# A graph layer on one core: the border of counted nodes at 740, nine slot blocks, a quarter of the row masks on ScalarE

## The chip, the cores and the metric

One NeuronCore of one Trainium2 chip runs the whole program. The metric is device time in microseconds of that core, the median of several executions; lower is better. Engines are called by their short names: PE is TensorE, DVE is VectorE, ACT is ScalarE, POOL is GpSimd, SP is the queue that only issues transfers.

## The reference, cut to what matters

3125 nodes with 256 features, 100,000 edges sorted by target node, two edge types. The targets are drawn as 3125 times the square of a uniform number, so low node numbers have far more edges than high ones.

```python
f = layernorm(x)
msgs[e] = relu(relu(f[src[e]] @ W_r.T + b_r) @ W_r.T + b_r)   # r = edge type of e
agg = segment_sum(msgs, dst)                                   # per target node
gates = agg @ W_ih.T + b_ih + b_hh                             # i, g, o are used
h = sigmoid(o) * tanh(sigmoid(i) * tanh(g))
x = x + (relu(relu(h @ W1.T + b1) @ W2.T + b2) @ W3.T + b3)
n = layernorm(x)
w = n @ wr + br   # of the 3125 nodes the 1561 highest are selected
x = x + n + where(selected, (gelu(n @ f1 + fb1) @ f2 + fb2) * w, 0)
```

## The kernel before, in words

**Messages.** A message depends on the source node and the edge type alone, so the kernel makes a table of 2 x 25 blocks of 128 rows once (`T` in SBUF and `message_table` in memory, a high and a low half in 16 bits). This is the first stage.

**Two ways to sum.** The sorted edges are cut into 782 tiles of 128. The nodes below the border `HOT * P` = 768 have many edges each and are *counted*: for each of the first `TH` = 393 tiles DVE makes a row mask `oh_row` (128 x 128, which row of its block the source is; `rows`, L1645 to 1653) and a key mask `oh_key` (128 x 50k, which of k slots and 50 blocks; `key`, L1634 to 1643), and PE multiplies them (`count`, L1283 to 1309) into a table of counts. A *window* is a run of m tiles that share k slots (at most 10); ACT copies its k x 50 columns of counts out of one of four banks (`evict`, L1001 to 1018). 128 slots make a slot block; each of the `NK` = 10 blocks is multiplied with the whole message table (`dense`: 50 matmuls in 12 pieces). `windows` (L99 to 120) chooses m and k so that the sum of k + 1 is least, and spreads what is left of `NK * P` over the last windows. The first slot block is full after tile 136.

The tiles from `COLD` = 382 on, 400 of them, are *gathered*: POOL issues one indirect DMA per tile (L941) into a ring of eight quads of four tiles, and PE adds them up with a one-hot mask from DVE (`visit`, L1318 to 1339, and `mask`). POOL waits before quad q until PE has done with quad q-8 (L935), and pauses at the quads listed in `PAUSES` (L930 to 934) until the quad before has landed. Spans of at most 128 nodes end in one of 16 sums (`close`).

**The rest** runs over seven supers (four blocks of nodes each, the last ones three and two): `aggT`, `gates`, `W1`, `W2`, `W3`, the second layer norm, `F1` (the hidden layer) and `down`. `aggT` of a super needs all spans of its nodes. Super 4 needs the gather up to tile 710, super 5 up to tile 759, super 6 all. The border's blocks 4 and 5 have a step of their own (`fifth`).

**The order of the work.** Every engine runs its own list in order. The list of PE comes from a planner (`schedule`, L591 to 668): it lets a counting tile start each 0.36 us at the earliest, takes 0.24 us a tile, 1.0 a dense piece, 1.25 a gathered tile and 3.0 a pause, and puts a visit in front of the next step where that quad and five more have landed by its own clock, or where nothing else is ready. A span's last visit is put off until its sum is free (`blocked`). None of this looks at the chip: once the list stands, PE waits at a visit for that quad, whatever else is ready.

The lists of DVE and ACT are sorted by the planner's times (`other_orders`, L672 to 732); `rows` stand up to four quads ahead of their tiles (`RR` = 4), keys 16 tiles.

Of the kernel before, what the change touches and what calls it, by code (L numbers as in the profile page):

```python
# [16 lines left out]
P = 128  # L17
# [6 lines left out]
def build(nc, x, src, dst, rel, w_rel_t, b_rel_col, b_rel_row, w_ih_t, b_ih_col, b_hh_col, w1_t, b1_col, w2_t, b2_col,  # L24
# [14 lines left out]
    NSEL = max(1, int(0.5 * N)) - 1  # L39
    W = 2 * D  # L40
    HOT = 6
    A = 2 * NB
    CENTER = NB * P // 2
    OR = 6
    RR = 4
    KR, MORE_KEYS = 9, 7
    KEYS_ON = KR + MORE_KEYS
    NK = 10
    WIDE = 10
    KEYS = WIDE * A  # L50
    BITS = 4
# [33 lines left out]
    def end_tile(b):  # L85
        return reach((b + 1) * P)[1]

    TH = end_tile(HOT - 1)
    COLD = first_tile(HOT)
    NQ = -(-(TE - COLD) // 4)  # L90
    FIRST_BURSTS, LATER_BURST = 14, 7
    PAUSES = [4 * i for i in range(1, FIRST_BURSTS + 1)]
# [8 lines left out]
    def windows():  # L101

        best = {TH: (0.0, 0, 0)}
        for t in range(TH - 1, -1, -1):
            ways = []
            for m in range(1, min(16, TH - t) + 1):
                k = slots_for(t, m)
                if k <= WIDE:
                    ways.append((best[t + m][0] + k + 1.0, m, k))
            best[t] = min(ways)  # L110
        made, t = [], 0
        while t < TH:
            made.append((t, best[t][1], best[t][2]))
            t += best[t][1]
        spare = NK * P - sum(k for _, _, k in made)
        assert spare >= 0
        for j in range(len(made) - 1, -1, -1):
            more = min(spare, WIDE - made[j][2])
            made[j] = (made[j][0], made[j][1], made[j][2] + more)
            spare -= more  # L120
        assert spare == 0
        return made
# [25 lines left out]
    def spans():  # L148


        made, t = [], COLD
        for s in range(NS):
            end = REACH[min(N, (start_of(s) + blocks(s)) * P)][1]
            while t < end:
                base = max(HOT * P, min(n for n in range(N) if t < REACH[n + 1][1]))
                z = max(z for z in range(t + 1, end + 1) if max(n for n in range(N) if z - 1 >= REACH[n][0]) < base + P)
                if 0 < end - z < 5:
                    z = t + (end - t + 1) // 2
                made.append((base, t, z))
                t = z  # L160
        return made
# [16 lines left out]

    def spans_in(s):
        return [w for w in range(NG) if first_super(w) <= s <= last_super(w)]  # L180
    assert all(0 < own(w) <= P for w in range(NG)) and GW[0][0] == HOT * P and GW[-1][0] + P >= N

    def lowest(t):
        if t < TH:
# [1 line left out]
        return GW[span_of(t)][0] if t < TE else 0  # L186

    def highest_hot(t):
        return P * (max(b for b in range(HOT) if t >= first_tile(b)) + 1)

    def highest(t):
        if t < COLD:
# [72 lines left out]
    with ExitStack() as ctx:  # L265
# [37 lines left out]
            return G.rearrange("p g n -> p (g n)")[:, 0:HC * n].rearrange("p (c n) -> p c n", c=HC) if s == NS - 1 else hT  # L303

        def counts(k):
            half = half_a if k % 2 == 0 else half_b
            return half[:, 0:P * A // 2].bitcast(F16).rearrange("p (n a) -> p n a", a=A)
        low_t = half_a[:, 0:TW]
        high_t = half_a[:, TW:2 * TW]
# [42 lines left out]
        agg_ring = sb("agg_ring", [P, AB, D])  # L352

        WR = sb("WR", [P, 2, KC, D])
        more_sums = sb("more_sums", [P, NK - 4 - (HOT - RING0), D])

        def slot_sums(k):
            if k < 4:
# [3 lines left out]
        sums_of += [WR[:, r, k, :] for r in range(2) for k in range(KC)]  # L362
        sums_of += [more_sums[:, i, :] for i in range(4)]
        sums_of += [agg_ring[:, i, :] for i in range(HOT - RING0)]
        assert len(sums_of) == AB + 8 and NK - 4 - (HOT - RING0) == 4

        def agg(w):
            return sums_of[w % (AB + 8)]
# [98 lines left out]
        stored = [sem(f"stored{i}") for i in range(2)]  # L467
        lists_ready = sem("lists_ready")
        keys_made = sem("keys_made")
        rows_made = sem("rows_made")  # L470
        counted = sem("counted")
        placed = sem("placed")
        chosen_ready = sem("chosen_ready")
# [194 lines left out]

        vector_steps, scalar_steps, gather_steps = [], [], []

        def other_orders():


# [11 lines left out]
            for t in range(TH):  # L685
                wait_at = place[("tile", t - t % 2)]
                vector.append((ahead(wait_at, 8.0, ("tile", t - KEYS_ON) if t >= KEYS_ON else None), 1, ("key", t)))
                if t % 4 == 0:
                    q = t // 4
                    i = place[("tile", max(0, t - 1))]  # L690
                    free = ("tile", 4 * (q - RR) + 3) if q >= RR else None
                    vector.append((ahead(i, 6.0, free), 0, ("rows", q)))
            for n in range(len(CHUNKS)):
                i = place[("chunk", max(0, n - 1))]
                vector.append((ahead(i, 5.0, ("chunk", n - OR) if n >= OR else None), 2, ("mask", n)))
# [250 lines left out]
        def _(act):  # L946
# [14 lines left out]
            def turn(s):  # L961
                for c in range(KC):
                    b = big("featT", s, c)
                    n = blocks(s) * P
                    nc.scalar.activation(fT[:, c, 0:n], b[:, 0:n], ACT.Copy).then_inc(big_free, 1)  # L965

            roots(1, 0, blocks(0))
            turn(0)
            roots(2, start_of(1), start_of(2))
# [51 lines left out]
            act.wait_ge(bias_ready, 1)  # L1021
            act.wait_ge(weights_in, 16 * N_LOADS)
            for kind, s in scalar_steps:
                if kind == "evict":
                    evict(s)
                elif kind == "aggT":
                    n = blocks(s) * P
                    for c in range(KC):
                        b = big("aggT", s, c)
                        nc.scalar.activation(aggT[:, c, 0:n], b[:, 0:n], ACT.Copy, scale=1 / SCALE).then_inc(big_free, 1)  # L1030
                elif kind == "fifth":
                    nc.scalar.activation(agg_ring[:, 0:HOT - RING0, :].rearrange("p t d -> p (t d)"), big("fifth", s)[:, 0:(HOT - RING0) * D], ACT.Copy).then_inc(big_free, 1)
                elif kind == "gates":
                    n = blocks(s) * P
                    for g in range(6):
                        b = big("gate", s, g)
                        nc.scalar.activation(G[:, g, 0:n], b[:, 0:n], ACT.Tanh if g in (2, 3) else ACT.Sigmoid,  # L1037
                                             bias=bg[:, g:g + 1]).then_inc(big_free, 1)
                    act.wait_ge(c_ready, s + 1)
                    nc.scalar.activation(G[:, 2:4, 0:n], G[:, 0:2, 0:n], ACT.Tanh).then_inc(tc_ready, 1)  # L1040
                elif kind == "W1":
                    n = blocks(s) * P
                    b = big("W1", s)
                    nc.scalar.activation(aggT[:, 0, 0:n], b[:, 0:n], ACT.Relu, bias=b1[:, :]).then_inc(big_free, 1)
                elif kind == "W2":
                    n = blocks(s) * P
                    b = big("W2", s)
                    nc.scalar.activation(aggT[:, 1, 0:n], b[:, 0:n], ACT.Relu, bias=b2[:, :]).then_inc(big_free, 1)
                elif kind == "W3":
                    roots(NS + 1 + s, start_of(s), start_of(s) + blocks(s))  # L1050
                elif kind == "n2T":
                    n = blocks(s) * P
                    for c in range(KC):
                        b = big("n2T", s, c)
                        nc.scalar.activation(n2T(s)[:, c, 0:n], b[:, 0:n], ACT.Copy).then_inc(big_free, 1)
                elif kind == "F1":
                    t, c = s
                    n = blocks(t) * P
                    b = big("F1", t, c)
                    nc.scalar.activation(hidden_of(t)[:, c, 0:n], b[:, 0:n], ACT.Gelu_apprx_tanh,  # L1060
                                         bias=fb1[:, c:c + 1]).then_inc(big_free, 1)

        @block.tensor
        def _(pe):
# [219 lines left out]
            def count(t):  # L1284
# [1 line left out]
                first, m, k = WINS[j]  # L1286
                b = BIG[at[("big", "window", j)] % 4]
                if t == 0:
                    pe.wait_ge(rows_made, 1)
                    pe.wait_ge(big_free, at[("big", "window", 0)] - 3)  # L1290
                if t % 2 == 0:
                    pe.wait_ge(keys_made, t // 2 + 1)
                elif t % 4 == 1:
                    ahead = starting(t, 4)
                    if len(ahead) > 2:
                        ahead = starting(t, 2)
                    if ahead:
                        pe.wait_ge(big_free, at[("big", "window", ahead[-1])] - 3)
                elif t + 1 < TH:
                    q = (t + 1) // 4  # L1300
                    if len(starting(t - 2, 4)) > 2 and starting(t, 2):
                        pe.wait_ge(big_free, at[("big", "window", starting(t, 2)[-1])] - 3)
                    pe.wait_ge(rows_made, q + 1)
                mm = nc.tensor.matmul(b[:, 0:k * A], oh_row[:, (t // 4 % RR) * 4 * P + t % 4 * P:(t // 4 % RR) * 4 * P + (t % 4 + 1) * P],  # L1304
                                 key_slot(t)[:, 0:k * A], start=(t == first),
                                 stop=(t == first + m - 1))
# [55 lines left out]
        def _(dve):  # L1362
# [82 lines left out]
            def make_windows():  # L1445
# [11 lines left out]

                far = tmp[:, 0:TH]
                nc.vector.tensor_tensor(low_t[:, 0:TH], low_t[:, 0:TH], win_low, ALU.max)
                step(nc.vector.scalar_tensor_tensor(far, tmax_b[:, 0:TH], float(HOT * P - 1), win_low, ALU.min, ALU.subtract))  # L1460
                nc.vector.tensor_tensor(far, far, span_t, ALU.is_ge)
                nc.vector.tensor_tensor(tmin_b, tmin_b, low_t, ALU.is_lt)
                step(nc.vector.tensor_tensor(tmax_b, tmax_b, high_t, ALU.is_ge))
# [182 lines left out]
            def rows(q):  # L1646
                if q >= RR:
                    dve.wait_ge(counted, ticked(4 * (q - RR) + 3))
                for i in range(min(4, TH - 4 * q)):
                    to = (q % RR) * 4 * P + i * P  # L1650
                    last = nc.vector.tensor_scalar(oh_row[:, to:to + P], iota16[:, 0:P], minus_row[:, 4 * q + i:4 * q + i + 1], 0.0,  # L1651
                                                   ALU.add, ALU.is_equal)
                last.then_inc(rows_made, 1)

            def dense_sum(k):
                bank = sm("dense", k)
# [3 lines left out]
            def choose():  # L1660
# [2 lines left out]
                step(nc.vector.scalar_tensor_tensor(slot_node[:, :], slot_node[:, :], away[:, 2:3], slot_own[:, :], ALU.mult,  # L1663
                                                    ALU.add))
                for (o, k), (lo, hi) in CHOSEN.items():
                    last = nc.vector.tensor_scalar(chosen[o, k], iota16[:, lo if not o else 0:hi if not o else P],
                                                   slot_node[:, k:k + 1], float(-P * (RING0 + o - 1) if o else 0), ALU.subtract,
                                                   ALU.is_equal)
                last.then_inc(chosen_ready, 1)

            moved = [0]
# [110 lines left out]
```

## Time and profile before

| | |
|---|---|
| median of 3 executions | 810.4 us (809.53 to 812.89) |
| the profiled execution | 813.29 us, of which its span (first to last instruction) 811.5 us |
| PE busy | 713.5 us (88%) |
| DVE, ACT, POOL busy | 443.0, 241.8, 430.7 us |
| mean granted clock | 0.961 |

The span has five stretches: messages to 126.9 us, counting with its dense products from 126.9 to 407.1, super 0 to 478.5, supers 1 to 3 to 638.1, and supers 4 to 6. From 130.6 to 738.6 us POOL issues gathers beside all of that. A view by stretches shows the busy time of each engine between two times; a wait is listed under the engine that stood still, with the instruction that released it.

### The profile page before, as it was taken

Reading aid. Unit: us, or ns where it says so; the run is one execution under the profiler, and the core shown is the slowest. Engines: PE = TensorE matmul, PEld = TensorE weight load, DVE = VectorE, ACT = ScalarE, POOL = GpSimd, SP = SyncE. Lnnn points to the kernel's source line nnn. Section 1 sums busy time; section 2 is a strip of 40 time slices with the busy share of each in tenths; the row PEclk is TensorE's granted clock in tenths of the full one; section 3 lists DMA queues with packets and bytes.
Section 4 is the critical chain, followed back from the end, with each engine's and each line's share of the span. In section 5 each row is a group of like instructions: output and inputs, shape, how many; then the busy total and the mean of one; then the engine's idle time right before and its main releaser. Section 6 shows DMA issues by size and latency. Waiting matters only on the chain.

```text
span 811.5 us, 9028 instructions
## 1 busy us (share of the span) xinstructions
PE 713.5 (88%) x2917; PEld 428.3 (53%) x2917; DVE 443.0 (55%) x1548; ACT 241.8 (30%) x406; POOL 430.7 (53%) x764
## 2 busy tenths in 40 slices
PE   2989995668799998998995799999999999889986
PEld 1666682124355554454662355656656466357655
DVE  6749679998878886661322502504226316115275
ACT  1343440111322333343121243232433233231601
POOL 5000004787777777776667767765427777763000
PEclk9999996999999999999998699999999999989999
DMA  9211113222233332333453333332213323331004
GB/s 265 80 53 51 55 66 97 72 81 79 76 92 91 92 102 76 92 94 89 128 195 97 92 92 103 89 93 70 61 32 92 104 84 100 96 91 53 1 0 159
DMA packets 39367, 71.67 MB, mean 88 GB/s; under 512 B 8447, under 2 KB 25872, under 8 KB 39312
## 3 DMA queue, kind: packets, MB, share of 16 engines
q0 software_dynamic: 19200, 52.45, 22.4%
q1 hardware_dynamic: 19296, 17.77, 6.8%
q10 hardware_dynamic: 816, 0.79, 0.4%
q8 instruction: 25, 0.41, 0.2%
q14 instruction: 30, 0.25, 0.1%
HBM read 61.23 MB, written 9.75 MB: 87 GB/s over the span
## 4 chain that ended last, share of the span: by engine, by line
PE 60%; DVE 15%; POOL 13%; issue 5%; DMA 4%; ACT 1%; SPq 0%; DVEq 0%; POOLq 0%
PE BIG L1150 19%; POOL ring L941 12%; PE SM L1233 10%; PE AG L1336 6%; PE BIG L1109 6%; PE SM L1317 6%; DVE oh_row L1651 5%; DMA ring<-message_table,rowT 3%; DVE oh_key L1641 3%; PE SM L1120 3%; PE AG L1120 3%; PE BIG L1187 2%; PE BIG L1304 2%; PE BIG L1090 2%; PE SM L1208 2%
## 5 line engine op out<-in xcount | busy, mean ns | idle before, releaser
L941 POOL DMA_INDIRECT ring<-message_table,rowT x400 | 409.0, 1023 | 269.6 <-DMA message_table<-late 118.0
L1336 PE MATMUL AG<-ring,onehot 128*128 128x512 f16 x400 | 105.0, 395 | 25.6 <-DMA ring<-message_table,rowT 25.1
L1233 PE MATMUL SM<-half_b,late 128*128 128x256 f32 x400 | 94.0, 382 | 0.9 <-ACT late L1060 0.6
L1233 PEld LDWEIGHTS SM<-half_b,late 128*128 128x128 f32 x400 | 74.4, 190 | 18.4 <-issue 5.7
L1651 DVE TENSOR_SCALAR oh_row<-iota,lists 128x128 f16<-128x128 f16 x393 | 78.1, 274 | 10.8 <-PE BIG L1304 10.7
L1336 PEld LDWEIGHTS AG<-ring,onehot 128*128 128x128 f16 x400 | 44.2, 116 | 73.1 <-DMA ring<-message_table,rowT 23.8
L1304 PE MATMUL BIG<-oh_key,oh_row 128*128 128x500 f16 (+5 forms) x225 | 65.3, 371 | 19.5 <-DVE oh_row L1651 18.3
L1150 PE MATMUL BIG<-fT,half_a 128*128 128x512 f32 (+1 forms) x192 | 81.6, 580 | 0.0
L1641 DVE TENSOR_SCALAR oh_key<-iota,lists 128x500 f16<-128x500 f16 (+5 forms) x225 | 67.5, 346 | 20.2 <-PE BIG L1304 19.8
L1150 PE MATMUL BIG<-half_b,half_a 128*128 128x512 f32 (+2 forms) x200 | 73.0, 521 | 0.5 <-ACT half_b L1030 0.5
L1014 ACT ACTIVATE half_a<-BIG 128x500 f16<-128x500 f32 (+5 forms) x69 | 37.0, 547 | 114.5 <-PE BIG L1304 112.6
L1553 DVE TENSOR_TENSOR late<-late 128x1024 f32<-128x1024 f32 (+2 forms) x7 | 7.8, 1111 | 114.7 <-ACT late L1037 114.7
L1317 PE MATMUL SM<-late,half_a 128*128 128x512 f16 x250 | 64.7, 385 | 0.3 <-ACT half_b L1017 0.3
L1686 DVE TENSOR_TENSOR onehot<-dst,iota_b 128x512 f16<-128x512 f16 (+3 forms) x118 | 46.0, 413 | 33.8 <-PE AG L1336 32.7
L1317 PE MATMUL SM<-late,half_b 128*128 128x512 f16 x250 | 63.0, 384 | 0.0
L1014 ACT ACTIVATE half_b<-BIG 128x500 f16<-128x500 f32 (+3 forms) x70 | 36.6, 541 | 78.2 <-PE BIG L1304 77.9
L1150 PEld LDWEIGHTS BIG<-fT,half_a 128*128 128x128 f32 x192 | 36.8, 192 | 40.4 <-issue 36.6
L1060 ACT ACTIVATE late<-BIG,fb 128x512 f32<-128x512 f32 (+2 forms) x56 | 35.6, 642 | 68.7 <-PE BIG L1150 68.7
L1150 PEld LDWEIGHTS BIG<-half_b,half_a 128*128 128x128 f32 x200 | 37.8, 190 | 31.6 <-issue 26.3
L1109 PE MATMUL BIG<-fT,WR 128*128 128x512 f32 (+2 forms) x112 | 48.1, 585 | 0.8 <-ACT fT L965 0.8
L1317 PEld LDWEIGHTS SM<-late,half_a 128*128 128x128 f16 x250 | 35.1, 141 | 22.1 <-issue 1.8
L1317 PEld LDWEIGHTS SM<-late,half_b 128*128 128x128 f16 x250 | 35.3, 141 | 21.0 <-issue 1.8
(199 smaller groups left out, 828.7 us busy)
## 6 DMA issues: line engine op xcount, KB each, us to landing
ring<-message_table,rowT POOLq DMA_INDIRECT x400, 2.8
message_table<-late SPq DMA_DIRECT2D x10, 512.0 KB, 3.5
out<-X SPq DMA_DIRECT2D x24, 128.0 KB
X<-in_x SPq DMA_DIRECT2D x4, 512.0 KB, 6.1
half_a<-in_f SPq DMA_DIRECT2D x1, 1024.0 KB, 5.5
half_b<-in_f SPq DMA_DIRECT2D x1, 1024.0 KB, 10.1
message_table<-late SPq DMA_DIRECT2D x2, 384.0 KB, 2.9
half_a<-in_w_ih_t SPq DMA_DIRECT2D x1, 768.0 KB, 4.1
```

The costliest lines, as they stand in the source:

```text
L941: nc.gpsimd.indirect_dma_start(ring[:, to * W:(to + 1) * W], None, table, bass.IndirectOffsetOnAxis(ap=rowT[:, t:t + 1], axis=0)).then_inc ...
L1014: last = nc.scalar.activation(counts(lo // P)[:, lo % P:lo % P + cut - lo, :], b[:, 0:(cut - lo) * A].rearrange("p (n a) -> p n a", a=A), ...
L1109: last = nc.tensor.matmul(b[:, 0:n], WR[:, r, k, m * P:(m + 1) * P], fT[:, k, 0:n], start=(k == 0), stop=(k == KC - 1))
L1120: last = nc.tensor.matmul(b[:, r * D:(r + 1) * D], h1T[:, r, k, j * P:(j + 1) * P], WR[:, r, k, :], start=(k == 0), stop=(k == KC - 1))
L1150: last = nc.tensor.matmul(bank[:, 0:n], weight(k), data(k), start=(k == 0), stop=(k == depth - 1))
L1233: last = nc.tensor.matmul(bank, hidden_of(s)[:, c, j * P:(j + 1) * P], F2[:, c, :], start=(c == 0), stop=(c == HC - 1))
L1304: mm = nc.tensor.matmul(b[:, 0:k * A], oh_row[:, (t // 4 % RR) * 4 * P + t % 4 * P:(t // 4 % RR) * 4 * P + (t % 4 + 1) * P], key_slot(t)[: ...
L1317: mm = nc.tensor.matmul(bank[:, :], counts(k)[:, :, a], T[:, a, :], start=(a == 0), stop=(a == A - 1), skip_group_check=True)
L1336: mm = nc.tensor.matmul(AG[w % 2][:, :], hot[:, :, i], ring[:, to:to + W], start=(c == FIRST_OF[w] and i == lo), stop=(c == LAST_OF[w] and ...
L1641: made = nc.vector.tensor_scalar(key_slot(t)[:, 0:k * A], iota16[:, 0:k * A], keyT[:, t:t + 1], None, ALU.is_equal)
L1651: last = nc.vector.tensor_scalar(oh_row[:, to:to + P], iota16[:, 0:P], minus_row[:, 4 * q + i:4 * q + i + 1], 0.0, ALU.add, ALU.is_equal)
L1686: nc.vector.tensor_tensor(onehot[:, (c % OR) * 4 * P:(c % OR + 1) * 4 * P].rearrange("p (n t) -> p n t", t=4)[:, :, lo:hi], dst16[:, t + l ...
```

## The change

The border is a number of its own, `HN` = 740, no longer `HOT * P`. By the same arithmetic in the code that gives 393 and 400 tiles, 386 tiles are now counted and the tiles from 375 on, 407 of them in 102 quads, are gathered. `NK` goes from 10 to 9. `windows` now weighs k * (0.084 + 0.0209 m) + 0.3 for a window: 145 windows instead of 139 in 34 instead of 25 runs of equal shape, and the columns of all counting matmuls go from 176,400 to 144,850 (mean of a tile 449 to 375). The first slot block is full after tile 132. Super 4 needs the gather's first 336 tiles in whole quads (332 before), super 5 388 (380 before). The two halves of SBUF that hold the counts change their turns, so that the last block is in the same half as before. The masks that place slots in nodes end at 740, with a memset of zeros behind.

The row masks of quads 0, 4, 8, ... (25 of 97) are made by ACT as relu(1 - |column - row|): up to four `Abs`, a wait for them, one `Relu` over the quad. They are counted on a semaphore of their own, and PE waits for the one of its quad's maker. The planner's costs are not changed.

```diff
+    HN = 740
-    NK = 10
+    NK = 9
-    TH = end_tile(HOT - 1)
-    COLD = first_tile(HOT)
+    TH = reach(HN)[1]
+    COLD = reach(HN)[0]
-                    ways.append((best[t + m][0] + k + 1.0, m, k))
+                    ways.append((best[t + m][0] + k * (0.084 + 0.0209 * m) + 0.3, m, k))
-                base = max(HOT * P, min(n for n in range(N) if t < REACH[n + 1][1]))
+                base = max(HN, min(n for n in range(N) if t < REACH[n + 1][1]))
-            half = half_a if k % 2 == 0 else half_b
+            half = half_a if (NK - k) % 2 == 0 else half_b
+        def by_dve(q):
+            return q % 4 != 0
-                    vector.append((ahead(i, 6.0, free), 0, ("rows", q)))
+                    if by_dve(q):
+                        vector.append((ahead(i, 6.0, free), 0, ("rows", q)))
+                    else:
+                        scalar.append((ahead(i, 9.0, free), 1, ("rows", q)))
+            def make_rows(q):
+                slot = oh_row[:, (q % RR) * 4 * P:(q % RR + 1) * 4 * P]
...
+                if q >= RR:
+                    act.wait_ge(counted, ticked(4 * (q - RR) + 3))
+                for t in range(n):
+                    last = nc.scalar.activation(slot[:, t * P:(t + 1) * P], iota[:, :], ACT.Abs,
+                                                bias=minus_row[:, 4 * q + t:4 * q + t + 1])
+                last.then_inc(rows_apart, 1)
+                made[0] += 1
+                act.wait_ge(rows_apart, made[0])
+                nc.scalar.activation(slot[:, 0:n * P], slot[:, 0:n * P], ACT.Relu, bias=ones[:, 0:1],
+                                     scale=-1.0).then_inc(rows_by_act, 1)
-                    pe.wait_ge(rows_made, q + 1)
+                    pe.wait_ge(rows_by_dve if by_dve(q) else rows_by_act, len([o for o in range(q + 1) if by_dve(o) == by_dve(q)]))
```

## Rows read from the trace of the kernel before

**Rows 1.** The chain that ended last, by line, from the page.

```profile
PE BIG L1150 19%; POOL ring L941 12%; PE SM L1233 10%; PE AG L1336 6%; PE BIG L1109 6%; PE SM L1317 6%; DVE oh_row L1651 5%; DMA ring<-message_table,rowT 3%; DVE oh_key L1641 3%; PE SM L1120 3%; PE AG L1120 3%; PE BIG L1187 2%; PE BIG L1304 2%; PE BIG L1090 2%; PE SM L1208 2%
```

**Rows 2.** Stretches: busy us (instructions) of PE, PEld, DVE, ACT, POOL; clock; DMA.

```profile
126.90:188.40 61.50, 38.42 (x154) 13.04 (x155) 61.21 (x295) 8.05 (x16) 44.03 (x58) 0.86 0.27 78
188.40:407.10 218.70, 200.66 (x910) 110.18 (x908) 147.13 (x604) 67.07 (x130) 155.14 (x256) 0.98 0.32 93
407.10:478.50 71.40, 57.32 (x169) 29.97 (x170) 20.21 (x53) 18.31 (x25) 51.03 (x86) 0.86 0.40 121
478.50:638.10 159.60, 159.60 (x610) 98.41 (x609) 50.24 (x128) 54.84 (x75) 95.59 (x134) 1.00 0.28 80
638.10:715.00 76.90, 68.08 (x262) 39.06 (x260) 27.00 (x69) 18.98 (x26) 56.22 (x80) 0.95 0.34 96
715.00:811.50 96.50, 83.97 (x396) 62.72 (x396) 45.91 (x152) 28.98 (x50) 16.69 (x30) 0.98 0.19 58
```

**Rows 3.** Waits over the whole span: total us, times, longest us.

```profile
POOL ring L941 <- PE AG L1336: 31.8, 8, 11.6
PE BIG L1304 <- DVE oh_row L1651: 31.4, 40, 4.2
```

**Rows 4.** Visits (L1336) up to a time: PE busy (count), PEld busy (count).

```profile
0.00:638.10 638.10, 78.51 (x297) 32.80 (x298) 0.96 0.31 92
0.00:715.00 715.00, 99.83 (x380) 41.94 (x380) 0.96 0.31 92
```

**Rows 5.** Gathers (L941) issued up to 638.1 us: POOL busy (count).

```profile
0.00:638.10 638.10, 337.47 (x328) 0.96 0.31 92
```

**Rows 6.** Timeline of POOL: the last of its long gaps before a gather.

```profile
606.11 1.01 POOL L941 DMA_INDIRECT ring<-message_table,rowT  x1 [11.64 <-PE AG L1336]
```

**Rows 7.** Timeline of PE: visits that waited for their quad.

```profile
446.64 1.90 PE L1336 MATMUL AG<-ring,onehot 128*128 128x512 f16 x4 [3.11 <-DMA ring<-message_table,rowT]
...
646.68 1.05 PE L1336 MATMUL AG<-ring,onehot 128*128 128x512 f16 x4 [1.65 <-DMA ring<-message_table,rowT]
...
713.10 1.89 PE L1336 MATMUL AG<-ring,onehot 128*128 128x512 f16 x4 [3.06 <-DMA ring<-message_table,rowT]
```

**Rows 8.** Timeline of POOL: gathers number 325, 380 and 388.

```profile
633.96 0.95 POOL L941 DMA_INDIRECT ring<-message_table,rowT  x1 [0.30 <-issue]
...
710.29 0.95 POOL L941 DMA_INDIRECT ring<-message_table,rowT  x1 [0.30 <-issue]
...
720.42 0.95 POOL L941 DMA_INDIRECT ring<-message_table,rowT  x1 [0.30 <-issue]
```

**Rows 9.** Timeline of PE: one counting tile, then dense, and the last 50 dense matmuls.

```profile
390.82 0.37 PE L1304 MATMUL BIG<-oh_key,oh_row 128*128 128x500 f16 x1
391.03 1.03 PE L1317 MATMUL SM<-late,half_a 128*128 128x512 f16 x4
...
395.12 10.96 PE L1317 MATMUL SM<-late,half_b 128*128 128x512 f16 x50
```

**Rows 10.** Timeline of DVE: row masks and key masks back to back.

```profile
141.12 0.77 DVE L1651 TENSOR_SCALAR oh_row<-iota,lists 128x128 f16<-128x128 f16 x4
141.81 0.54 DVE L1641 TENSOR_SCALAR oh_key<-iota,lists 128x400 f16<-128x400 f16 x2
...
143.95 0.60 DVE L1641 TENSOR_SCALAR late<-iota,lists 128x500 f16<-128x500 f16 x2
```

**Rows 11.** Groups of ACT: count, busy us, mean ns.

```profile
L1037 ACT ACT_TABLE_LOAD x7 | 9.0, 1283 | 0.1
...
L1055 ACT ACTIVATE fT<-BIG 128x512 f32<-128x512 f32 x10 | 5.5, 596 | 18.4 <-PE BIG L1090 18.4
...
L959 ACT ACTIVATE sd<-ve 128x4 f32<-128x4 f32 x10 | 2.1, 205 | 42.2 <-DVE ve L1525 23.6 <-DVE ve L1404 18.6
```

**Rows 12.** Gathers (L941) in two stretches of 60 us: POOL busy (count).

```profile
130.00:190.00 60.00, 43.84 (x35) 0.88 0.26 74
430.00:490.00 60.00, 42.26 (x44) 0.83 0.33 96
```

More of the change, by code:

```diff
@@ L180, in spans_in @@
         return [w for w in range(NG) if first_super(w) <= s <= last_super(w)]
-    assert all(0 < own(w) <= P for w in range(NG)) and GW[0][0] == HOT * P and GW[-1][0] + P >= N
+    assert all(0 < own(w) <= P for w in range(NG)) and GW[0][0] == HN and (HOT - 1) * P < HN <= HOT * P and GW[-1][0] + P >= N
     def lowest(t):
@@ L188, in highest_hot @@
     def highest_hot(t):
-        return P * (max(b for b in range(HOT) if t >= first_tile(b)) + 1)
+        return min(HN, P * (max(b for b in range(HOT) if t >= first_tile(b)) + 1))
     def highest(t):
@@ L354, in build @@
         WR = sb("WR", [P, 2, KC, D])
-        more_sums = sb("more_sums", [P, NK - 4 - (HOT - RING0), D])
+        more_sums = sb("more_sums", [P, 4, D])
         def slot_sums(k):
@@ L364, in build @@
         sums_of += [agg_ring[:, i, :] for i in range(HOT - RING0)]
-        assert len(sums_of) == AB + 8 and NK - 4 - (HOT - RING0) == 4
+        assert len(sums_of) == AB + 8 and NK - 4 - (HOT - RING0) <= 4
         def agg(w):
@@ L469, in build @@
         keys_made = sem("keys_made")
-        rows_made = sem("rows_made")
+        rows_apart = sem("rows_apart")
+        rows_by_act = sem("rows_by_act")
+        rows_by_dve = sem("rows_by_dve")
         counted = sem("counted")
@@ L965, in turn @@
                     nc.scalar.activation(fT[:, c, 0:n], b[:, 0:n], ACT.Copy).then_inc(big_free, 1)
+            made = [0]
+            def make_rows(q):
+                slot = oh_row[:, (q % RR) * 4 * P:(q % RR + 1) * 4 * P]
+                n = min(4, TH - 4 * q)
+                if q == 0:
+                    act.wait_ge(keys_ready, 1)
+                    act.wait_ge(consts, N_CONSTS)
+                if q >= RR:
[8 more added lines that the diff above has]
+                                     scale=-1.0).then_inc(rows_by_act, 1)
             roots(1, 0, blocks(0))
@@ L1023, in _ @@
             for kind, s in scalar_steps:
-                if kind == "evict":
+                if kind == "rows":
+                    make_rows(s)
+                elif kind == "evict":
                     evict(s)
@@ L1288, in count @@
                 if t == 0:
-                    pe.wait_ge(rows_made, 1)
+                    pe.wait_ge(rows_by_act, 1)
                     pe.wait_ge(big_free, at[("big", "window", 0)] - 3)
@@ L1459, in make_windows @@
                 nc.vector.tensor_tensor(low_t[:, 0:TH], low_t[:, 0:TH], win_low, ALU.max)
-                step(nc.vector.scalar_tensor_tensor(far, tmax_b[:, 0:TH], float(HOT * P - 1), win_low, ALU.min, ALU.subtract))
+                step(nc.vector.scalar_tensor_tensor(far, tmax_b[:, 0:TH], float(HN - 1), win_low, ALU.min, ALU.subtract))
                 nc.vector.tensor_tensor(far, far, span_t, ALU.is_ge)
@@ L1652, in rows @@
                                                    ALU.add, ALU.is_equal)
-                last.then_inc(rows_made, 1)
+                last.then_inc(rows_by_dve, 1)
             def dense_sum(k):
@@ L1665, in choose @@
                 for (o, k), (lo, hi) in CHOSEN.items():
-                    last = nc.vector.tensor_scalar(chosen[o, k], iota16[:, lo if not o else 0:hi if not o else P],
+                    z = min(hi, HN) - lo
+                    last = nc.vector.tensor_scalar(chosen[o, k][:, 0:z], iota16[:, lo if not o else 0:lo + z if not o else z],
                                                    slot_node[:, k:k + 1], float(-P * (RING0 + o - 1) if o else 0), ALU.subtract,
                                                    ALU.is_equal)
+                    if z < hi - lo:
+                        last = nc.vector.memset(chosen[o, k][:, z:hi - lo], 0.0)
                 last.then_inc(chosen_ready, 1)
```

## The prediction

> **What bounds the kernel now.** I read the chain of waits by line first. Two kinds of work carry most of it: PE's matmuls, and POOL's gather with 12% [rows 1]. So the question is which of the two ends last, and where. The busy time by stretches says it. While the first 137 tiles are counted (126.9 to 188.4 us) DVE is busy 61.2 of 61.5 us and PE 38.4 [rows 2]: DVE sets the pace, and PE's largest wait for masks over the whole span is 31.4 us [rows 3]. From there to 407.1 us PE is busy 201 of 219 us. In super 0 PE is busy 57 of 71, in supers 1 to 3 all of 160, in supers 4 and 5 up to 715.0 us 68 of 77 [rows 2].
>
> The gather has to be read beside this, as a count. At 638.1 us POOL had issued 328 gathers and PE had visited 296 (297 with the one begun) [rows 4, 5]: 32 apart, which is the whole ring. POOL had stood still for PE 31.8 us in 8 waits, all but about 1 us of it during supers 1 to 3, the last for 11.6 us before the gather at 606.1 [rows 3, 6]. PE then needs 36 more tiles before super 4 can start, drains the ring, and waits for the last quad until 646.7. Super 5 needs the first 380 tiles: the 380th is issued at 710.3 and PE gets on at 713.1 [rows 7, 8]. Super 0 shows the same: before `W2` PE waits for tile 208 until 446.6 [rows 7]. So at three places the gather is what lets PE go on, and in between, PE's fixed order of visits makes the gather stand still.
>
> **The change part by part.** All sums are for the profiled execution: span 811.5 us, 813.3 with what lies around it, which is 2.9 above the median of 810.4.
>
> *Counting on PE.* 31,550 columns go. A tile of 500 takes 0.21 us (390.82 to 391.03 [rows 9]), so 13.2 us go. A slot block has 50 dense matmuls, and 50 take 10.96 us [rows 9]: 11.0 go. Seven visits more cost 1.5. PE's work falls by 22.7 us, nearly all before 407 us.
>
> *Masks on DVE.* Four row masks follow each other in 0.69 us (141.12 to 141.81 [rows 10]), so 0.17 each; ACT takes 98 of them over, 16.9 us. A key mask of 400 columns takes 0.23 and one of 500 0.26 (a pair of 0.54 and of 0.60, less the 0.08 by which neighbours overlap [rows 10]); at that slope the mean one loses 0.02, and 386 instead of 393 make about 9 us less. The first slot block needs 133 tiles of about 0.13 + 0.20 us and some 4 us of other masks, so 48 instead of 60 us: the DVE-bound stretch ends 12 us sooner.
>
> *Row masks on ACT.* Not shown before. A short ACT instruction takes 0.205 us, one of 512 columns 0.596 [rows 11]. Four `Abs` of 128 columns by interpolation 0.30 each, the `Relu` 0.60, together 1.8 us a quad and 45 in all. The lower bound is 4 x 0.205 + 0.6 = 1.4 us; the upper, all five at 0.6 with two table loads of 1.28, 5.5 us, 139 in all. ACT is busy 75 of 280 us in these stretches [rows 2], so either fits on the average. What is queued behind a quad on ACT are evictions, and PE waits for those with four banks; I take nothing, and price the other case below.
>
> *Small edits.* Nine more runs of windows are 18 short DVE instructions in the message stage, nine memsets more on POOL at the start, and nine instead of ten terms in super 0's `aggT`: about 1 us each way, the first two behind PE's matmuls, which are back to back there. If that cover is gone they cost 2 us.
>
> *The gather.* It starts when the message table is stored, which nothing here moves. It has seven tiles more, and needs them earlier in its own count: super 4 waits for 336 instead of 332 tiles, super 5 for 388 instead of 380. The 388th is issued 10.1 us after the 380th [rows 8]. So at an unchanged pace super 5 starts 10.1 us later, and from there to the end PE has 96.5 us of work, of which 84 busy, that the change leaves alone [rows 2].
>
> *Does the stand-still shrink?* This decides the sign. The planner's list for counting is shorter by 12 dense pieces of 1.0 and seven tiles of about 0.4, some 15 of its microseconds, or ten gathered tiles at its 1.44 a tile with pauses. A part of that is returned: before, the sums' limit (`blocked`) held visits at quad 42 until `fifth`; the border moves that to quad 44. I count one quad less in front of each step of supers 0 to 3: 204 instead of 208 before `W2` of super 0, 292 instead of 296 at the end of super 3. Between none and three less is possible.
>
> So PE, done with counting some 15 us sooner, still meets the gather in super 0: a quad earlier in the list is 5.0 us earlier on the chip (four tiles at 1.25). Also the gather itself runs slowly while DVE is saturated: 1.25 us busy a gather between 130 and 190 us against 0.96 later [rows 12], 10 us in all there. With DVE's saturated stretch a fifth shorter and fewer masks behind it I take 4 us of 10 (bounds 0 and 10). Supers 1 to 3 then start 9 us earlier and, PE-bound as they are, end at 629 instead of 638 us, with 292 visits. The ring lets POOL be 32 ahead, so gather 325 is issued when the next quad has been visited, at 629.9, instead of 634.0 [rows 8]. The gather is 4.1 us earlier there, and from there on it never stands still, before or after. Super 5: 10.1 - 4.1 = 6.0 us later. The 15 us gained while counting are idle time of PE in front of supers 4 and 5 instead.
>
> The sum: 811.5 + 6.0 = 817.5 us of span, by the median 816.4. With 296 visits in front the last quads aren't held back and it is 1 to 2 later than before, with 288 about 11 to 12: 811 to 823 by the median.
>
> **A rule of the skill.** The Trainium skill, SBUF — State Buffer, section "Who interferes with whom", says that a `tensor_scalar` of DVE in its two-port mode takes the port pair that it shares with GpSimd, and blocks GpSimd for the whole instruction. The trace agrees in direction: the 1.25 against 0.96 us above falls where DVE makes nothing but such masks. By that rule the change takes a sixth of DVE's blocking instruction time away, and an estimate in proportion would give back 2 of the 10 us, near the 4 that I take.
>
> **Rivals.**
> *A, the gather's stand-still goes: faster, about 800 us.* If PE's earlier arrival at supers 1 to 3 isn't held up in super 0, the visits there come earlier too. For: PE's work falls by 22.7 us and PE was fully busy in supers 1 to 3. Against: PE waited for tile 208 in super 0 already [rows 7], and the list has nearly as many visits in front. Price: 15 us from counting, less 4 for visits that move behind it, gives 811.5 - 11 = 800.5, by the median 799.4. It decides where the stand-still falls from 31.8 below 31.8 - 10.1 = 21.7 us.
> *B, the gather runs 10 us faster beside a less busy DVE: no change, about 809.* Six us more than I took: 817.5 - 6 = 811.5, by the median 810.4 or a little less. For: all of the slow gathers lie where DVE is busy throughout. Against: DVE stays saturated for 48 of the 60 us.
> *C, ACT is late: slower, about 824.* Each quad may hold an eviction back by its 1.8 us, 45 us in all. PE has some 15 us in hand before it meets the gather; if half of the 45, 22 us, come through to PE, 7 are left over, and 816.4 + 7 = 823.4. Against: the windows are long at first (12, 9, 9 tiles) and dense pieces stand between the tiles later.
> That ACT's masks aren't used can't be, as PE waits for them.
>
> **How the numbers follow.** Forecast 0.50 (of it 0.40 slower, 0.10 within 0.5%), A 0.22, B 0.17 (0.13 no change, 0.04 faster), C 0.11. That gives faster 0.26, same 0.23, slower 0.51; 0.5%, 4 us, is what a measurement of this kernel can tell from none. The range of 8 in 10 takes in half of A and C: 801 to 825. The forecast's own is 811 to 823.
>
> **What would show it.** After: 386 counting and 450 dense matmuls; the first dense matmul near 176 us (188.4 before), the last before 392 (406). In super 0 PE waits for the gather before `W2`, at about 438. Supers 1 to 3 still take 160 us with PE full, and end near 629. Then a longer idle stretch of PE, waiting for a landing, before super 4 (begin near 649) and above all before super 5 (near 721, idle 13 us or more, 7 before), with POOL's stand-still for PE still at 25 to 32 us. I am wrong if that stand-still falls below 22 us or super 5 starts before 713; then A or B holds. If PE waits on `oh_row` or evictions for over 30 us, C does.

## The result, and the profile after

The changed kernel takes 815.84 us (median of 20 executions, 811.76 to 817.36), before on the same chip 809.65: a ratio of 1.0075 (95% interval 1.006 to 1.0091), 6 us slower. 816.4 was forecast, slower by 6.

The two profiled executions differ less: 814.03 us after (span 812.2) and 813.29 before. That of before lies 3.6 us above its median of 809.65, that of after 1.8 below. So what follows compares stretches and counts; a difference of 4 us between two traces' ends isn't read.

The page of after, busy times first, then its chain by line. The gather (now L950) has gone from 12% of the chain to 26%, the first place [rows 1].

```profile
PE 701.9 (86%) x2865; PEld 425.6 (52%) x2865; DVE 420.2 (52%) x1466; ACT 280.9 (35%) x533; POOL 427.7 (53%) x780
...
POOL ring L950 26%; PE BIG L1180 19%; PE SM L1263 10%; PE BIG L1139 6%; PE AG L1366 5%; DMA ring<-message_table,rowT 4%; PE SM L1150 3%; PE BIG L1217 3%; PE AG L1150 3%; PE BIG L1120 2%; PE SM L1238 1%; DMA X<-in_x 1%; POOL pause_out L942 1%; PE BIG L1167 1%; DVE oh_key L1597 1%
```

The same stretches as in [rows 2], cut where the first dense matmul starts, the last one ends, the hidden layers (`F1`) of super 0 and of super 3 end, and super 5 starts (busy of PE, PEld, DVE, ACT, POOL; clock; DMA):

```profile
124.60:174.60 50.00, 32.26 (x150) 15.08 (x151) 49.64 (x253) 25.23 (x67) 34.88 (x44) 0.72 0.32 93
174.60:383.60 209.00, 190.07 (x857) 103.50 (x855) 130.88 (x533) 88.58 (x204) 146.87 (x251) 0.96 0.33 93
383.60:465.70 82.10, 58.39 (x165) 28.89 (x164) 21.18 (x56) 18.30 (x25) 54.07 (x103) 0.83 0.37 112
465.70:625.60 159.90, 159.25 (x610) 98.61 (x609) 51.08 (x130) 54.84 (x75) 97.00 (x133) 1.00 0.29 81
625.60:717.40 91.80, 75.51 (x274) 43.18 (x273) 30.38 (x77) 18.96 (x26) 66.83 (x91) 0.89 0.33 95
717.40:812.20 94.80, 83.41 (x396) 62.54 (x394) 45.47 (x151) 28.99 (x50) 15.75 (x29) 0.97 0.19 58
```

In [rows 2] the third stretch begins 1 us behind the last dense matmul. From that matmul's end, before:

```profile
406.10:478.50 72.40, 57.32 (x169) 30.01 (x170) 21.17 (x55) 18.31 (x25) 51.74 (x87) 0.86 0.40 121
```

Up to the end of counting the change does what it says: the DVE-bound stretch is 50 us long instead of 61.5, the last dense matmul ends at 383.6 instead of 406.1. Then PE loses it again. From there to the end of super 0 it takes 82 us instead of 72 (58 and 57 busy), supers 1 to 3 take 160 us with PE full as before, and the stretch of supers 4 and 5 is 92 us instead of 77, with 16 idle instead of 9.

Waits of after over the whole span, for [rows 3]: POOL stands still for PE as long as before (31.8), while PE's waits for landings rise from 25.1 in 10 to 43.1 us in 18. First three lines of before, then after:

```profile
PE AG L1336 <- DMA ring<-message_table,rowT: 25.1, 10, 4.0
PE BIG L1304 <- ACT half_b L1014: 0.7, 1, 0.7
PE BIG L1304 <- ACT half_a L1017: 0.6, 1, 0.6
```

```profile
PE AG L1366 <- DMA ring<-message_table,rowT: 43.1, 18, 8.2
...
POOL ring L950 <- PE AG L1366: 32.2, 10, 11.6
...
PE BIG L1334 <- DVE oh_row L1681: 19.4, 29, 1.4
...
PE BIG L1334 <- ACT half_b L1042: 4.1, 3, 2.0
...
PE BIG L1334 <- ACT half_a L1042: 3.6, 5, 2.0
```

PE's timeline of after, the largest of these waits, for [rows 7]: behind counting, before `W1` of super 0 (two), before super 0's second norm, before super 4 (two), before super 5 (two).

```profile
392.63 1.89 PE L1366 MATMUL AG<-ring,onehot 128*128 128x512 f16 x4 [8.18 <-DMA ring<-message_table,rowT]
...
422.95 1.57 PE L1366 MATMUL AG<-ring,onehot 128*128 128x512 f16 x4 [4.37 <-DMA ring<-message_table,rowT]
427.81 1.90 PE L1366 MATMUL AG<-ring,onehot 128*128 128x512 f16 x4 [3.30 <-DMA ring<-message_table,rowT]
...
445.25 1.90 PE L1366 MATMUL AG<-ring,onehot 128*128 128x512 f16 x4 [6.22 <-DMA ring<-message_table,rowT]
...
638.52 1.87 PE L1366 MATMUL AG<-ring,onehot 128*128 128x512 f16 x4 [4.02 <-DMA ring<-message_table,rowT]
643.48 1.90 PE L1366 MATMUL AG<-ring,onehot 128*128 128x512 f16 x4 [3.10 <-DMA ring<-message_table,rowT]
...
710.57 1.90 PE L1366 MATMUL AG<-ring,onehot 128*128 128x512 f16 x4 [3.91 <-DMA ring<-message_table,rowT]
715.60 1.90 PE L1366 MATMUL AG<-ring,onehot 128*128 128x512 f16 x4 [3.13 <-DMA ring<-message_table,rowT]
```

In the order of after the visits in front of `W2` of super 0 are 204 tiles, at the end of super 3 292, in front of super 4 336 and of super 5 388. By the clocks of the two traces super 3 ends 12.4 us earlier than before, super 4 starts less than 2 us earlier and super 5 2.4 us later. The first gather began at 128.4 here and at 130.6 before; counted from it, super 3 ends 10.3 us earlier and super 5 starts 4.6 later.

### The profile page after: what moved, and what is told of

Its sections match the earlier page's. It is cut to its first block, busy times and chain, and to the rows that moved or that the text cites. A ratio compares the mean times of both kernels' runs of the same rounds, so it can differ in the third digit from the quotient of the medians.

```text
span 812.2 us, 8981 instructions
## 1 busy us (share of the span) xinstructions
PE 701.9 (86%) x2865; PEld 425.6 (52%) x2865; DVE 420.2 (52%) x1466; ACT 280.9 (35%) x533; POOL 427.7 (53%) x780
## 4 chain that ended last, share of the span: by engine, by line
PE 51%; POOL 27%; issue 12%; DMA 5%; DVE 3%; ACT 1%; SPq 0%; DVEq 0%; POOLq 0%
POOL ring L950 26%; PE BIG L1180 19%; PE SM L1263 10%; PE BIG L1139 6%; PE AG L1366 5%; DMA ring<-message_table,rowT 4%; PE SM L1150 3%; PE BIG L1217 3%; PE AG L1150 3%; PE BIG L1120 2%; PE SM L1238 1%; DMA X<-in_x 1%; POOL pause_out L942 1%; PE BIG L1167 1%; DVE oh_key L1597 1%
## 5 line engine op out<-in xcount | busy, mean ns | idle before, releaser
L950 POOL DMA_INDIRECT ring<-message_table,rowT x407 | 406.3, 998 | 269.1 <-issue 115.9
L1366 PE MATMUL AG<-ring,onehot 128*128 128x512 f16 x407 | 111.6, 406 | 44.2 <-DMA ring<-message_table,rowT 43.1
L1366 PEld LDWEIGHTS AG<-ring,onehot 128*128 128x128 f16 x407 | 45.0, 117 | 96.5 <-DMA ring<-message_table,rowT 44.7
L1719 DVE TENSOR_TENSOR onehot<-dst,iota_b 128x512 f16<-128x512 f16 (+3 forms) x130 | 50.3, 415 | 57.9 <-PE AG L1366 56.9
L1671 DVE TENSOR_SCALAR oh_key<-iota,lists 128x450 f16<-128x450 f16 (+8 forms) x218 | 60.3, 331 | 30.9 <-PE BIG L1334 30.5
L1334 PE MATMUL BIG<-oh_key,oh_row 128*128 128x450 f16 (+8 forms) x218 | 57.0, 354 | 17.0 <-DVE oh_row L1681 12.5
L1042 ACT ACTIVATE half_b<-BIG 128x350 f16<-128x350 f32 (+8 forms) x83 | 38.1, 484 | 60.9 <-PE BIG L1334 60.5
L1681 DVE TENSOR_SCALAR oh_row<-iota,lists 128x128 f16<-128x128 f16 x288 | 54.8, 270 | 2.1 <-PE BIG L1334 2.1
L1347 PE MATMUL SM<-late,half_a 128*128 128x512 f16 x200 | 52.2, 387 | 0.1
L1042 ACT ACTIVATE half_a<-BIG 128x400 f16<-128x400 f32 (+6 forms) x62 | 29.2, 502 | 43.1 <-PE BIG L1334 42.7
L1334 PEld LDWEIGHTS BIG<-oh_key,oh_row 128*128 128x128 f16 x218 | 20.6, 107 | 42.2 <-DVE oh_row L1681 21.0
```

What stands on the lines that cost most here:

```text
L950: nc.gpsimd.indirect_dma_start(ring[:, to * W:(to + 1) * W], None, table, bass.IndirectOffsetOnAxis(ap=rowT[:, t:t + 1], axis=0)).then_inc ...
L1042: last = nc.scalar.activation(counts(lo // P)[:, lo % P:lo % P + cut - lo, :], b[:, 0:(cut - lo) * A].rearrange("p (n a) -> p n a", a=A), ...
L1347: mm = nc.tensor.matmul(bank[:, :], counts(k)[:, :, a], T[:, a, :], start=(a == 0), stop=(a == A - 1), skip_group_check=True)
L1366: mm = nc.tensor.matmul(AG[w % 2][:, :], hot[:, :, i], ring[:, to:to + W], start=(c == FIRST_OF[w] and i == lo), stop=(c == LAST_OF[w] and ...
L1671: made = nc.vector.tensor_scalar(key_slot(t)[:, 0:k * A], iota16[:, 0:k * A], keyT[:, t:t + 1], None, ALU.is_equal)
L1719: nc.vector.tensor_tensor(onehot[:, (c % OR) * 4 * P:(c % OR + 1) * 4 * P].rearrange("p (n t) -> p n t", t=4)[:, :, lo:hi], dst16[:, t + l ...
```

## The experiments

Ratios are to the kernel before on the same chip, with their 95% interval. In e9 the masks hold columns that nothing reads. "Theory" and "rival" are those of the expectation in front of each result. Gather 168 is the 168th of POOL's gathers, issued shortly before counting ends; its distance from the first one is the measure of the gather's pace while counting. The stand-still is POOL's waiting for PE at a full ring.

| | border, blocks | windows | row masks | planner's super costs | median us | ratio |
|---|---|---|---|---|---|---|
| e6 | 768, 10 | new | DVE | old | 800.30 | 0.9866 (0.9834 to 0.9899) |
| e3 | 768, 10 | new | DVE and ACT | old | 801.31 | 0.9891 (0.9854 to 0.9929) |
| e1 | 740, 10 | old | DVE | old | 814.38 | 1.0039 (1.0016 to 1.0062) |
| e2 | 740, 9 | new | DVE | old | 812.39 | 1.0019 (0.9998 to 1.004) |
| e8, the change | 740, 9 | new | DVE and ACT | old | 815.78 | 1.0059 (1.0034 to 1.0084) |
| e5 | 768, 10 | old | DVE | from the trace | 804.73 | 0.9905 (0.9871 to 0.994) |
| e4 | 740, 9 | new | DVE and ACT | from the trace | 801.06 | 0.9883 (0.9852 to 0.9914) |
| e10 | 740, 9 | new | DVE | from the trace | 799.94 | 0.9874 (0.9846 to 0.9902) |
| e7 | 768, 10 | new | DVE | from the trace | 794.05 | 0.9787 (0.9749 to 0.9825) |
| e9 | 768, 10 | new, masks 500 wide | DVE | old | 814.24 | 1.0054 (1.0032 to 1.0075) |

**e1, the border alone.** In the changed kernel:

```diff
-    NK = 9
+    NK = 10
-                    ways.append((best[t + m][0] + k * (0.084 + 0.0209 * m) + 0.3, m, k))
+                    ways.append((best[t + m][0] + k + 1.0, m, k))
-            return q % 4 != 0
+            return True
```

> The kernel before with the border at 740 alone: ten slot blocks, the old choice of windows, all row masks on VectorE. Theory (the gather decides, and what it costs is its seven tiles less what its stand-still shrinks): the order of visits now has 304 tiles in front of super 4's chunk-only run instead of 296, so the ring is freed two quads earlier; 10.1 us for the later tile of super 5 less about 7: 0 to 6 us slower than before, stand-still of the gather for TensorE 22 to 28 us. Rival 1 (seven tiles simply cost their 1.44 us each): 9 to 11 us slower. Rival 2 (counting decides): no change or up to 1 us faster.

3.7 us slower, inside the theory's 0 to 6 and not 9 to 11. POOL's stand-still for PE fell to 24.8 us, as it should with 304 instead of 296 tiles visited before the end of super 3. So the border's price depends on how many visits stand in front of super 4.

**e2, all row masks on DVE.** The last line of e1's diff alone. (Wherever that line is changed, PE's first wait names DVE's semaphore instead of ACT's.)

> The changed kernel with all row masks on VectorE again; border, nine blocks and windows as changed. Theory: ScalarE's masks speed up counting, but TensorE waits 8 us for a landing right behind counting and again in super 0, so 0 to 2 us slower than the changed kernel; the first dense matmul near 182 us instead of 174.4, the wait behind counting shorter. Rival (ScalarE's masks delay evictions and cost time): at least 4 us faster than the changed kernel, ratio to before 1.002 or less. Rival (the freed VectorE is what speeds the gather): 4 us slower or more.

812.39 us, between the theory (slower than the change) and the rival (1.002 or less); the ratio of 1.0019 is the rival's. The changed kernel is 1.0075 and 1.0059 in its two sets of runs, so ScalarE's masks cost 3 to 4 us here. The theory missed it.

**e3, the border back at 768 with ten blocks.**

```diff
-    HN = 740
+    HN = 768
-    NK = 9
+    NK = 10
```

> The changed kernel with the border back at 768 and ten blocks: the windows of fewer columns and ScalarE's row masks stay, 400 tiles are gathered as before. Theory: the order behind counting is that of before, the gather has its old count; TensorE is done with counting about 10 us sooner, waits for the gather in super 0, and gains only the quicker gather beside a less busy VectorE: 1 to 5 us faster than before. Rival A (counting decides): 9 to 12 us faster. Rival C (ScalarE late): not faster.

8.8 us faster than before by the ratio (0.9891), 9.3 by the medians, which is more than the theory's 5 and at the edge of rival A's 9. The trace says that it isn't A: gather 168 is issued 245.6 us after the first one, 255.6 before, so the gather itself was 10 us quicker, and its stand-still for PE is still 28.2 us.

**e4, another order.** In the changed kernel:

```diff
-                    return 0.24 * len(down_parts(s[0])[s[2]])
+                    return 0.43 * len(down_parts(s[0])[s[2]])
-                return {"fifth": 0.25, "aggT": 0.3, "gates": 1.4, "W1": 0.24, "W2": 0.12, "W3": 0.24, "n2T": 0.25, "F1": 0.24}[kind] * nb
+                return {"fifth": 0.9, "aggT": 0.9, "gates": 2.57, "W1": 0.43, "W2": 0.22, "W3": 0.45, "n2T": 0.25, "F1": 0.43}[kind] * nb
```

> The changed kernel with another order alone: the planner's costs of the steps of the supers are set to what the trace shows (gates 2.57 a block instead of 1.4, F1 and W1 0.43 instead of 0.24, and so on), so more visits stand in front of them: 328 instead of 292 tiles before the end of super 3. Theory (the gather's stand-still behind TensorE's order is what eats the gain): the stand-still falls from 32 to under 10 us, super 5 starts 12 to 18 us earlier, and the kernel is 10 to 18 us faster than the changed one: 798 to 806. Rival (the gather's own pace decides, its stand-still is slack): within 3 us of the changed kernel.

801.06 us, some 15 us faster than the change, as the theory has it. Its wait list shows where from: POOL's stand-still for PE is 5.2 us instead of 32.2. Counted from the first gather, super 5 starts 12.5 us earlier. Counting is untouched: gather 168 after 246.7 us, 247.2 in the change.

```profile
POOL ring L950 <- PE AG L1366: 5.2, 3, 3.2
```

**e5, the same order costs in the kernel before.** The diff of e4.

> The kernel before with the planner's costs of the supers' steps as in e4 and nothing else. Theory (the gather's stand-still behind TensorE's order is time of the kernel in either version): 332 instead of 296 tiles are visited before the end of super 3, the stand-still of 31.8 us falls under 12, super 5 starts 4 to 9 us earlier: 801 to 807, less gain than e4 because TensorE comes 13 us later out of counting than in the changed kernel. Rival (only the changed kernel is held by that order): within 3 us of before.

804.73 us, stand-still 8.3 us: the theory's 801 to 807. Before was held by that order too, only less. One part of the theory isn't in the trace: super 5 starts 0.9 us earlier (714.0 instead of 714.9), not 4 to 9. The gain lies behind that, where visits that were done earlier are missing: 91.2 us to the end instead of 96.6.

**e6, the new windows alone.** e3 with the last line of e1's diff.

> e3 with all row masks on VectorE: the kernel before with the new choice of windows alone (border 768, ten blocks). Theory (the narrower key masks quicken the gather while counting, who makes the row masks does not matter to it): within 2 us of e3, so 799 to 803; gather 168 issued 243 to 248 us after the first one, 256 before. Rival (ScalarE's masks cost 4 us, as e2 against the changed kernel suggests): 796 to 798. Rival (ScalarE's masks are what gained in e3): 805 or more.

800.30 us and gather 168 after 244.0 us: the theory. Against e3 ScalarE's masks show no price beyond the intervals, though their direction (1 us by the medians) is that of e2.

**e7, windows and order.** e6 with the diff of e4.

> e6 with the planner's costs of e4: border 768, ten blocks, new windows, row masks on VectorE, and visits spread over the supers. Theory (both gains add, as far as the gather allows): 6 to 10 us faster than e6, 790 to 796, and the fastest of all. Rival (TensorE is the limit once the gather is not): within 3 us of e6.

794.05 us, 0.9787: the fastest, 17 us under before and 22 under the change.

**e8, the changed kernel again.** No edit.

> The changed kernel as it is, beside the others on one chip. Against e2 it tells whether ScalarE's row masks have a price: theory (none) 812 to 814, rival (some 4 us, spread over a slower gather while counting) 815 to 817. Its trace tells how far the gather's pace while counting differs from one execution to the next: gather 168 was issued 247.2 us after the first one.

815.78 us, the rival's 815 to 817, and gather 168 after 248.0 us instead of 247.2. Kernels that differ in the planner's costs alone repeat this pace within 0.5 us (255.6 before and 255.5 in e5, 247.2 in the change and 246.7 in e4, 244.0 in e6 and 243.6 in e7) but for one pair: 244.6 in e2 and 246.6 in e10. So the 3 us between e2 and the change may lie in this pace, but that isn't shown: e10 has no masks by ScalarE and is as slow as e4, which has them.

**e9, wide key masks.** In e6:

```diff
-                made = nc.vector.tensor_scalar(key_slot(t)[:, 0:k * A], iota16[:, 0:k * A], keyT[:, t:t + 1], None,
+                made = nc.vector.tensor_scalar(key_slot(t)[:, 0:WIDE * A], iota16[:, 0:WIDE * A], keyT[:, t:t + 1], None,
```

> e6 (windows alone) with every key mask made 500 columns wide on VectorE; windows, matmuls, evictions and the order are those of e6, and the columns that are too many are never read. Theory (wide key masks slow the gather while counting, and that is what the narrower windows gain): gather 168 issued 253 us or more after the first one (244 in e6, 256 before), 6 to 11 us slower than e6: 806 to 811. Rival (the fewer columns on TensorE and ScalarE gain it): within 3 us of e6, gather 168 below 247 us.

814.24 us, 14 us slower than e6, and gather 168 after 261.4 us, later than before, where not every mask in the first windows is wide (of the key masks that begin from 130 to 190 us, 87 of 138 have 500 columns). The theory's direction with more than its size. Counting itself is slowed too, the last dense matmul ends at 411.9 instead of 392.3, so the 14 us aren't the gather's alone; its own part is read from the trace. The gathers of one and the same time, first e9, then e6:

```profile
140.84 1.90 POOL L950 DMA_INDIRECT ring<-message_table,rowT  x1 [0.31 <-issue]
143.04 0.95 POOL L950 DMA_INDIRECT ring<-message_table,rowT  x1 [0.30 <-issue]
144.29 1.90 POOL L950 DMA_INDIRECT ring<-message_table,rowT  x1 [0.30 <-issue]
146.49 0.95 POOL L950 DMA_INDIRECT ring<-message_table,rowT  x1 [0.30 <-issue]
```

```profile
140.21 0.95 POOL L950 DMA_INDIRECT ring<-message_table,rowT  x1 [0.30 <-issue]
141.46 0.94 POOL L950 DMA_INDIRECT ring<-message_table,rowT  x1 [0.30 <-issue]
142.71 0.98 POOL L950 DMA_INDIRECT ring<-message_table,rowT  x1 [0.30 <-issue]
144.00 0.95 POOL L950 DMA_INDIRECT ring<-message_table,rowT  x1 [0.30 <-issue]
```

In these rows every second gather takes twice as long, and so on in e9 to some 170 us. DVE is as busy in either. In 130 to 174 us: POOL's gathers (busy, count) of e9 and of e6, then all of DVE of e9 and of e6:

```profile
130.00:174.00 44.00, 32.92 (x24) 0.50 0.24 69
```

```profile
130.00:174.00 44.00, 31.27 (x31) 0.61 0.33 96
```

```profile
130.00:174.00 44.00, 43.97 (x204) 0.50 0.24 69
```

```profile
130.00:174.00 44.00, 43.97 (x227) 0.61 0.33 96
```

24 gathers against 31, with DVE saturated in both. The key masks that begin there take the same time in sum: 99 of 0.346 us on average in e9, 111 of 0.312 in e6.

**e10, the border under the mended order.** e2 with the diff of e4.

> e2 (border 740, nine blocks, new windows, row masks on VectorE) with the planner's costs of e4. Against e7 only the border and the block count differ, now without a stand-still of the gather. Theory (without it the border costs only what its later tile and its visits cost, 10 us less than TensorE's 11 us from the block that is gone): 0 to 5 us slower than e7, 794 to 799. Rival (the border costs its 12 us whatever the order): 804 to 808.

799.94 us, 5.9 us above e7 by the medians and 7 by the ratios: past the theory's 5, under the rival's 10. With the old order the same step, e6 to e2, costs 12.1 us. ScalarE's masks cost about 1 us here (e4, 801.06), inside the intervals. Though counting ends 8.5 us earlier than in e7 (383.2 and 391.7), PE waits 35.5 us for landings instead of 18.2, nearly all of it up to the end of super 0.

## Why the prediction was right

**The gather decides, and its later tiles cost more than counting saves.** POOL's stand-still for PE, the place from which the sign was to be read, stayed at 32.2 us (25 to 32 forecast, 22 the limit for rival A). e4 took it away without touching the counting, and 15 us came back. The price of the border with the ninth block as the last one is e6 against e2: windows alone 0.9866, with both 1.0019. Gather 325 shows how it comes about, first e6, then e2:

```profile
616.83 0.95 POOL L950 DMA_INDIRECT ring<-message_table,rowT  x1 [0.30 <-issue]
```

```profile
625.57 0.94 POOL L950 DMA_INDIRECT ring<-message_table,rowT  x1 [4.38 <-PE AG L1366]
```

In e6 296 visits stand in front of super 3's hidden layer, in e2 292, so there the ring holds this gather until that layer and one more quad are done: 495.1 us after the first one instead of 488.2. Those 7 us and the 10 of the eight later tiles make 17, and super 5 starts 16.5 us later in e2's trace (12 by the medians: the profiled execution of e6 is 4.8 us faster than its median). In e1, with 304 visits in front, gather 325 goes out 4.4 us earlier than before, counted in the same way, and the border costs 3 to 4 us. No run has nine blocks without the border, so their shares aren't told apart.

**The order.** 204 and 292 visits, one quad less, is what the new order has; in front of super 0's second norm it has 212, as before. Super 3 ended at 625.7, 629 forecast.

**Counting.** First dense matmul 174.7 us (176 forecast), last 383.6 (before 392). By [rows 4] a visit takes 0.26 us, so seven cost 1.8 and not 1.5, which changes nothing. ScalarE needs 2.0 us a quad, not 1.8 (first and last instruction of it in the timeline):

```profile
123.83 1.26 ACT L987 ACTIVATE oh_row<-iota,lists 128x128 f16<-128x128 f32 x4
...
125.12 0.72 ACT L992 ACTIVATE oh_row<-oh_row,ones 128x512 f16<-128x512 f16 x1
```

No table load comes with them (22 in either kernel). PE's waits for evictions are 7.7 us in all, 1.3 before, in a stretch that the gather ends anyway, and those for DVE's row masks fell from 31.4 to 19.4: rival C as it was put didn't happen. A smaller price of these masks did, 3 to 4 us against e2, where the sum had nothing; by which way they cost it is open.

**Mis-sized: the gather's pace while counting.** The term was 4 of 10 us, from DVE's saturation. Gather 168 came 8.4 us sooner after the first one (255.6 to 247.2), in e2 without ScalarE 11.0. So rival B's amount was nearly met and its time wasn't. With the 5.0 us of a quad less, 8.4 would let supers 1 to 3 start 13.4 us earlier; counted from the first gather they start 10.6 earlier (9 forecast), for in super 0 PE waited 6.2 us for tile 212, in front of the step whose count of visits hadn't fallen, and that wasn't in the sum. Gather 325 went out 5.0 us earlier by that count (4.1 forecast). Super 4 started at 646.2 (649 forecast), super 5 at 717.3 (721). The idle time was forecast mostly before super 5 and is halved between the two, 8 us before super 4 and 7.5 before super 5.

**Luck.** That 816.4 lies within 1 us of 815.84 is in part luck. The sum was made for the profiled execution, and between the two profiled executions the span grew by 0.7 us and not by 6.0. By the medians it is 6.2, because that of before is 3.6 us slower than its median and that of after 1.8 faster; and the terms above were off both ways.

**The reason for that term was wrong.** I put the slow gathers to DVE's saturation and weighed the port rule of the Trainium skill (SBUF — State Buffer, "Who interferes with whom") in proportion to the time of DVE's masks. e9 against e6 refutes both: with DVE full and the key masks' time the same in either, key masks of 500 columns let 24 gathers through in 44 us and those of e6, 100 to 400 columns but for a few wider ones, 31; and moving a quarter of the row masks off DVE helped the gather in no run. What counts is how wide the key masks are. Whether that works by the length of the single instruction or by the columns written in a given time, no run tells apart. By that section of the Trainium skill, whichever of the two comes second is blocked until the other's instruction has ended. One such wait doesn't give the alternation of 0.95 and 1.90 us: the longest DVE instruction of e9 between 130 and 174 us takes 0.48 us, half of what the slow gathers take more. No run here shows the port, and why every second gather is the slow one is open.

## What to carry to other kernels

Where a queue of transfers with a ring feeds an engine that works through a fixed list, count transfers issued and consumed at each step of the list: if the ring is full at one place and empty at the next, work saved elsewhere turns into waiting, and the list is what to mend. A planner's costs at half of what the trace shows (F1 at 0.24 instead of 0.43 us) are worth mending first: 6 to 8 us in the kernel before, some 15 in the changed one. Measure the parts of a bundled change apart: here the windows gained 10 us, and the border with its nine blocks lost 12.

## What was not expected of the hardware

An indirect gather of POOL took 0.94 to 0.98 us beside the narrow key masks of e6 (mostly 100 to 400 columns) on DVE, and every second one 1.90 us beside masks of 500 columns, with DVE 43.97 of 44 us busy in both. PE's mean granted clock, a mix of its levels of 1.2 and 2.4 GHz, fell from 0.961 to 0.937 with work taken away: 0.72 instead of 0.86 while the first tiles are counted, 0.89 instead of 0.95 in supers 4 and 5, where PE waits more, and 1.00 in supers 1 to 3 in both, where it doesn't. The clock isn't where the 6 us are: supers 1 to 3, with PE full, take 160 us in both, and from super 5 to the end it is 94.8 us after and 96.5 before.
